# The second seam: the normed block split ahead of its transposes instead of behind them

**Profile.** One profiled execution on the slowest core, in us unless ns is written; L12 is line 12 of the kernel. 1 busy time (PEld: TensorE's weight loads), 2 busy tenths in 40 slices (PEclk: granted clock), 3 DMA queues, 4 the chain that ended last, 5 costly groups with the idle time before them and its releaser, 6 DMA issues. The chain is left out here.

```text
span 1802.9 us, 28195 instructions
## 1 busy us (share of the span) xinstructions
PE 1641.5 (91%) x8886; PEld 1302.9 (72%) x8886; DVE 1047.7 (58%) x2355; ACT 804.3 (45%) x1811; POOL 664.5 (37%) x649
## 2 busy tenths in 40 slices
PE   6599999867999847999999999999999999999876
PEld 5455565456888636888888888888878888888765
DVE  5477777294665564545645646546555455555584
ACT  4157777643222224534544444444444354345443
POOL 4313121343333223533542542533433444344342
PEclk9789999988999969999999999999999999999988
DMA  4822120022112030001000000010010000000011
GB/s 142 146 40 39 21 31 9 24 84 83 35 53 60 17 102 30 25 7 30 23 6 29 23 12 23 23 35 6 21 31 6 23 29 12 17 12 13 1 47 47
DMA packets 72543, 63.74 MB, mean 35 GB/s; under 512 B 7203, under 2 KB 54177, under 8 KB 72460
## 3 DMA queue, kind: packets, MB, share of 16 engines
q1 hardware_dynamic: 72478, 62.93, 13.6%
HBM read 50.80 MB, written 11.69 MB: 35 GB/s over the span
## 5 line engine op out<-in xcount | busy, mean ns | idle before, releaser
L1079 POOL TENSOR_TENSOR a_probs<-a_probs,a_rinv 128x128 f32<-128x128 f32 (+7 forms) x256 | 285.6, 1147 | 598.2 <-DVE a_rinv L1271 598.2
L1288 DVE TENSOR_TENSOR a_pt_l<-bank,a_pt_h 128x256 fp32r<-128x256 f32 (+1 forms) x448 | 220.0, 499 | 387.9 <-ACT a_pt_h L1190 381.8
L1190 ACT ACTIVATE a_pt_h<-bank 128x256 fp32r<-128x256 f32 (+1 forms) x448 | 199.2, 445 | 538.3 <-PE bank L1428 537.1
L1232 DVE CUSTOM_DVE_ANT_0 a_probs<-slot,mask 128x1024 f32<-128x1024 f32 (+7 forms) x256 | 192.0, 753 | 57.5 <-PE slot L223 54.1
L1428 PE MATMUL bank<-ident,a_probs 128*128 128x128 f32 x1152 | 205.2, 278 | 15.6 <-DVE a_pt_l L1288 8.4
L727 DVE CUSTOM_DVE_ANT_0 a_junk<-slot,mask 128x128 f32<-128x128 f32 (+7 forms) x256 | 181.1, 752 | 65.0 <-PE slot L751 63.8
L1153 ACT ACTIVATE a_probs<-a_probs,a_low 128x1024 f32<-128x1024 f32 (+7 forms) x256 | 197.8, 777 | 19.2 <-DVE a_low L1232 15.9
L711 ACT ACTIVATE a_pt<-bank 128x512 f32<-128x512 f32 (+3 forms) x384 | 161.4, 499 | 57.2 <-PE bank L778 54.4
L1428 PEld LDWEIGHTS bank<-ident,a_probs 128*128 128x128 f32 x1152 | 142.9, 141 | 56.2 <-DVE a_pt_l L1288 23.5
L223 PE MATMUL bank<-a_pt_h,a_vh 128*128 128x256 f32 (+1 forms) x448 | 178.4, 398 | 0.0
L223 PE MATMUL slot<-a_kh,a_qh 128*128 128x512 f32 (+3 forms) x384 | 133.7, 348 | 12.8 <-DVE a_vt L1244 5.5
(11 more groups left out here) (309 smaller groups left out, 3616.8 us busy)
## 6 DMA issues: line engine op xcount, KB each, us to landing
wq_raw<-in_L_attn_w_q SPq DMA_DIRECT2D x32, 256.0 KB, 5.9
a_wo_raw<-in_L_attn_w_o SPq DMA_DIRECT2D x32, 256.0 KB
f_raw<-in_L_ffn_qweight_gu SPq DMA_DIRECT2D x80, 64.0 KB, 2.2
a_q_stack<-q_parts SPq DMA_DIRECT2D x30, 128.0 KB
f_raw<-in_L_ffn_qweight_down SPq DMA_DIRECT2D x10, 256.0 KB, 3.6
q_first<-q_parts SPq DMA_DIRECT2D x18, 128.0 KB, 9.0
acc<-in_L_attn_resid SPq DMA_DIRECT2D x8, 256.0 KB, 5.3
q_parts<-p_rh SPq DMA_DIRECT2D x8, 256.0 KB, 2.3
```

The lines of the kernel that those rows point to most:

```text
L1079: pool.tensor_tensor(block_of(u, b), block_of(u, b), rinv[:, u % NB, b:b + 1].to_broadcast([P, width(u, b)]), ALU.mult).then_inc(norm_done, 1)
L1190: act.activation(pt_h[:, n % 4, c:HALF], tbank[n % 2][:, c:HALF], ACT.Copy).then_inc(pt_hi, 1)
L1232: dve.tensor_tensor_reduce(block_of(u, b), slot_of(n)[:, 0:w], mask[:, T - w:T], 1.0, 3e38, ALU.add, ALU.min, low[:, i, b:b + 1]).then_inc ...
L1288: dve.tensor_tensor(pt_l[:, n % 4, c:HALF], tbank[n % 2][:, c:HALF], pt_h[:, n % 4, c:HALF].bitcast(F32), ALU.subtract).then_inc(pt_lo, 1)
```

**Old kernel.**

| what | value |
|---|---|
| time, median of 3 runs (lowest, highest) | 1809.22 us (1807.01, 1809.25) |
| the profiled execution: time, span | 1804.6 us, 1802.9 us |
| busy in the whole span: PE, DVE, ACT, POOL | 91%, 58%, 45%, 37% |
| from the seam's first statistics to the end of its last subtraction | 621.87 to 656.05 us |
| in 640 to 645 us, busy of 5 us: DVE, ACT, PE, POOL | 4.67, 1.85, 1.11, 1.04 us |
| a GpSimd subtraction 128x512 into float32r (L1046, at 663.36 us) | 1.27 us |

**Reference program.**

```python
x = x + _layernorm(_L0_ffn_ref(_layernorm(x, axis=-1), ...), axis=-1)   # outer norm and sum: first half of the seam
x = x + _layernorm(_L1_attn_ref(_layernorm(x, axis=-1), ...), axis=-1)  # inner norm: second half of the seam
```

**Modification.** Only the second seam gets the new argument `parts`, two double-buffered float32r tiles. ScalarE does its norming activation twice, once into `xn` and once, rounded, into the high part; GpSimd subtracts the high part from `xn` into the low part. TensorE turns both parts, high into one bank and low into the other, and ScalarE copies both banks. VectorE's subtraction is gone.

```diff
+    def split(self, pool, b):
+
+        pool.wait_ge(self.xn_hi, b + 1)
+        if b >= 2:
+            pool.wait_ge(self.turned, b - 1)
+        pool.tensor_tensor(self.parts[1][:, b % 2, :], self.xn[:, b % 2, :], self.parts[0][:, b % 2, :].bitcast(F32),
+                           ALU.subtract).then_inc(self.xn_lo, 1)
...
     def scalar(self, act, s):
...
             if b >= 2:
                 act.wait_ge(self.turned, b - 1)
             act.activation(self.xn[:, b % 2, :], self.y[:, b % self.RING, :], ACT.Identity, scale=self.rstd[1][:, b:b + 1],
                            bias=self.shift[1][:, b:b + 1]).then_inc(self.xn_ready, 1)
+            if self.parts is not None:
+                act.activation(self.parts[0][:, b % 2, :], self.y[:, b % self.RING, :], ACT.Identity, scale=self.rstd[1][:, b:b + 1],
+                               bias=self.shift[1][:, b:b + 1]).then_inc(self.xn_hi, 1)
+        if self.parts is not None:
+            b = s - 3
+            if 0 <= b < TB:
+                act.wait_ge(self.turned, b + 1)
+                for to, bank in zip(self.turned_to, self.turn_banks):
+                    act.activation(to[:, :, b * P:(b + 1) * P], bank[:, :].rearrange("p (k t) -> p k t", k=KT), ACT.Copy).then_inc(self.lo, 1)
+            if s < TB:
+                self.root(act, 1, s)
+            return
...
     def vector(self, dve, s):
...
-        if not last and 0 <= b < TB:
+        if not last and self.parts is None and 0 <= b < TB:
...
     def tensor(self, pe, b):
+        if self.parts is not None:
+            pe.wait_ge(self.xn_lo, b + 1)
+            if b:
+                pe.wait_ge(self.lo, 2 * b)
+            for part, bank in zip(self.parts, self.turn_banks):
+                for k in range(KT):
+                    t = pe.transpose(bank[:, k * P:(k + 1) * P], part[:, b % 2, k * P:(k + 1) * P].bitcast(F32), self.ident[:, :])
+            t.then_inc(self.turned, 1)
+            return
...
                 turns(pool, body)
-                for b in range(TB):
-                    way.gpsimd(pool, b)
+                for s in range(TB + 2):
+                    if s < TB:
+                        way.gpsimd(pool, s)
+                    if s >= 2:
+                        way.split(pool, s - 2)
```

More of the change, by code:

```diff
@@ L82, with __init__ @@
     STEPS = TB + 3
-    def __init__(self, core, name, consts, x_src, x_dst, out, ready, tiles, turned_to=None, turn_banks=None, keep=None):
+    def __init__(self, core, name, consts, x_src, x_dst, out, ready, tiles, turned_to=None, turn_banks=None, keep=None, parts=None):
         self.ident, _, self.eps, _ = consts
-        self.keep = keep
+        self.keep, self.parts = keep, parts
         self.src = x_src.rearrange("(b p) d -> b p d", p=P)
@@ L106, in __init__ @@
         self.turned, self.hi, self.lo = sem("turned"), sem("hi"), sem("lo")
+        if parts is not None:
+            self.xn_hi, self.xn_lo = sem("xn_hi"), sem("xn_lo")
     SMALL = 4 * TB * 6
@@ L201, in vector @@
                 if not last:
-                    dve.wait_ge(self.xn_ready, s - self.RING + 1)
+                    dve.wait_ge(self.xn_ready if self.parts is None else self.xn_hi, s - self.RING + 1)
             dve.wait_ge(self.inverted[0], s + 1)
@@ L1792, in swiglu @@
         way = Seam(core, "s2", consts, x_src, x_dst, lambda b: acc[:, b, :], lambda eng, b: eng.wait_ge(S["added"], ADDED + b + 1),
-                   Seam.tiles(sb), (xh, xl), (core.banks[2], core.banks[3]))
+                   Seam.tiles(sb), (xh, xl), (core.banks[2], core.banks[3]), parts=[sb(f"xn_{n}", [P, 2, D], F32R) for n in ("hi", "lo")])
         def turns(eng, body):
```

**Outcome.** New time over old: 1.0056, so slower.

The changed kernel takes 1818.61 us (median of 4 runs, 1815.39 to 1822.01) against 1809.24 us (1807.01 to 1809.53): ratio 1.0056, 95% interval 1.0041 to 1.0070. The profiled execution has a span of 1813.7 us, against 1802.9. Each kernel has one such execution, and every length of the seam given here is read from it; the times are medians of several.

A forecast was written before the change was run, and what follows sets the result against it. Second seam: VectorE's 4.27 us step gives way to a ScalarE-TensorE ring. From 635.2, six rounds of 4.9, then 3.4 and 1.15, end at about 669.2, against 656.05: 1809.2 + 13.1 = 1822.3 us, range 1816 to 1826.

The forecast's parts named there:

- ring of waits: Second seam: ScalarE's two activations and two copies, TensorE's eight transposes and hand-over, waiting on each other, about 4.9 us per round.
- the forecast of 13.1: Second seam: its last operation ends at about 669.2 instead of 656.05, 13.1 us more.
- The late start: Seam's start: first low part waits for GpSimd's addition of block 2, ending 631.68; first block turned at 635.2.
- a last round without activations: Seam's end: after six rounds of 4.9 us, one more without ScalarE's activations, 3.4 us.
- last copies: Seam's end: ScalarE's final copies after the last transposes, 1.15 us.
- granted clock of 0.50: TensorE in the second seam: expected to stay at its 1.2 GHz level despite eight transposes for four.
- The way to a faster kernel that was named: Doubled transposes restore TensorE's full clock, rounds fall below VectorE's shortened step: 1807 us; faster given 0.04.
- VectorE's gift: Second seam: the 0.69 us subtraction taken from VectorE per block is largely empty, as it partly hides the square-root wait.
- the forecast's 0.4: Second seam: roughly 0.4 us saved per VectorE step, in five steps, if VectorE's shortened step set the pace.
- Nothing is given back later: After the second seam: the next stage begins behind a barrier, so the whole 13.1 us stays in the time.

**Why the prediction was right: slower, by a ring of waits.**

**The main cause.** The change made two engines wait for each other once per block. ScalarE norms block b only when block b-2 is turned, and its copies stand behind those activations; TensorE, which now fills both banks with every block, waits for the copies. In the changed kernel this ring takes 4.67 us per round, where a step took 4.27 before, and the seam grew from 34.18 to 45.38 us. These 11.2 us cover the 9.4 us between the medians.

That the ring costs this, and not the amount of work, is shown by kernels that keep all the work. Behind the ring stands a second path: GpSimd subtracts for a block only behind its addition for a later one. With this order alone reversed the round stayed at 4.67 us and the seam took 43.61 us. With ScalarE also copying ahead of its activations the seam took 37.31 us and the kernel 1813.6 us; with a second pair of banks in place of that, 36.35 us and 1811.5 us (the kernel before took 1810.0 beside them). So opening the ring, with nothing else changed, gave 6.3 us at one joint and 7.3 at the other. With ScalarE's order alone reversed it gave 3.8 us (41.60), because GpSimd's path of 4.28 us per block then set the pace; this second path the prediction did not have.

**The ring, said to be about 4.9 us.** Right in kind, 0.23 too long. The sum was two activations at 0.72, copies of 0.55 and 0.58, transposes of 2.22 and hand-overs of 0.1 to 0.2. In the trace the copies start 0.48 apart, and the eight transposes take 653.01 + 1.06 - 652.13 = 1.94 us, because the second four overlap the end of the first four; a group's 1.11 may not simply be doubled. The hand-overs were 0.15 and 0.10. Over six rounds that is 6 x 0.23 = 1.4 of the 1.9 us by which the forecast of 13.1 exceeded the 11.2.

**The late start, first block turned at 635.2.** The first low part stands behind GpSimd's third addition. The first block was turned at 634.35 + 1.06 = 635.41, in an execution whose seam began 0.48 us later, so within 0.3 us. What the late start costs depends on the rest. With GpSimd's subtraction moved ahead alone it came 3.1 us sooner and the seam lost only 1.8 us, as the ring went on; with ScalarE copying first in both kernels the same move took 41.60 - 37.31 = 4.3 us off, part of it by taking GpSimd's 4.28 us per block down to 3.89.

**The end: a last round without activations of 3.4 us and last copies of 1.15.** Measured 666.65 - 663.44 = 3.21 and 1.08 us.

**TensorE stays at the granted clock of 0.50.** It did, with busy time up from 1.12 to 1.94 us in five. The way to a faster kernel that was named, full clock from doubled transposes, did not come about, nor with a second pair of banks and 1.97 us in five.

**VectorE's gift of 0.69 us per block is largely empty.** Shown by the kernel with a second pair of banks, where VectorE sets the pace again: 3.89 us per step against 4.27, so 0.38 us came through, as the forecast's 0.4 said. The rest of the subtraction had run while VectorE waited for the square root.

**Nothing is given back later.** The next stage did begin behind the barrier, 11.5 us later counted from the seam's start; the median moved 9.4 us and the ratio's interval is 7.4 to 12.7 us of 1809. In the four kernels with other orders or banks the median stood above the kernel before by as much as the seam, within 0.8 us. The forecast of 1822.3 us was 3.7 us above the median, 1.9 of it in the seam as above. The other 1.8 us lie outside it (11.2 against 9.4). Single executions of the changed kernel differ by up to 6.6 us (1815.39 to 1822.01), so their cause stays open.

**What order does not explain.** With a second pair of banks and GpSimd subtracting first the seam is still 2.2 us longer than before: 1.3 us are gained up to the last block and 3.5 us lost behind it. Between y and `xl` of a block there is now one more activation, a GpSimd subtraction of 1.26 us, four more transposes and a copy in place of VectorE's subtraction, and the last block goes through all of them with nothing beside it. That this work is the 3.5 us was read from the timelines; no run took a part of it out.

**What to carry to other kernels.**

When work moves from a full engine to idle ones, list for each engine what stands ahead of it in program order and look for a ring: two engines that release each other once per item, with everything between two releases added up. Halving the number of items that buffers hold (here both banks for one block) can close such a ring although no engine is busy all the time. Look for the path just behind the ring too: opening the ring gave 3.8 us with GpSimd's order left as it was, and 6.3 us with that order reversed. And price the drain: what a block still has to go through stands alone behind the last one. Here that stretch grew by 3.5 us even with the ring open.

**What the runs showed of the hardware.**

VectorE's small operation on two inputs in SBUF (the shift, 128x1, median 0.16 us) lasted until the GpSimd subtraction beside it ended. Timeline of the changed kernel:

```profile
632.12 1.26 POOL L147 TENSOR_TENSOR f_xn_lo<-f_xn,f_xn_hi 128x512 fp32r<-128x512 f32 x1
...
632.73 0.67 DVE L199 SCALAR_TENSOR_TENSOR f_small<-f_small 128x1 f32<-128x1 f32 x1
```

It took 0.67 us and ended at 633.40, with GpSimd's instruction (633.38). The one in the next step, beside no GpSimd instruction, took 0.16. With GpSimd subtracting first and ScalarE copying first this befell three of the 16 shifts, the longest 0.94 us; in the kernel before none was above 0.16. Statistics that ran beside GpSimd kept their 0.69 us.

The Trainium skill, page "SBUF — State Buffer", section "SBUF: two separate sides", says that a VectorE operation with two SBUF inputs and a GpSimd operation that reads SBUF take one shared port pair as an exclusive lock: the one that starts first holds it for its whole instruction and the other blocks. The trace agrees: GpSimd's began at 632.12 and the shift at 632.73, and they ended at 633.38 and 633.40.

How long the next stage's first products stay slow differs between the traces and does not follow the length of the seam. Behind the very first, five products took 0.63 us in the changed kernel, eight in the kernel before and twelve with four banks, the last of these 5.26 us after the first product; the later ones take 0.39. With one trace per kernel it is not shown whether the kernel or the execution decides this. The slow ones start 0.43 us apart and the later ones 0.23, so by an estimate from these rows the seven by which the first and the last of these traces differ are worth 1.4 us of the whole time. This is why the lengths of the seam, and not the spans of single executions, are compared above.
